# The list of unique tokens of a routed layer, built with one-hot products instead of scatters through memory

**Profile.** How to read it: one execution, slowest core, us unless ns; L and a number is a source line. 1 busy time by engine, 2 the same in 40 slices (tenths; PEclk the granted TensorE clock), 3 DMA queues, 4 the chain that set the end, 5 groups by cost and what they waited for, 6 DMA issues and landing times. The chain is left out here.

```text
span 1325.5 us, 33273 instructions
## 1 busy us (share of the span) xinstructions
PE 1198.8 (90%) x12722; PEld 1021.9 (77%) x12722; DVE 906.3 (68%) x2063; ACT 556.2 (42%) x959; POOL 622.9 (47%) x990
## 2 busy tenths in 40 slices
PE   5899999999999999999999999873899899999993
PEld 4667777777777777777777777663889899999993
DVE  5667677777777778668767777756898755554441
ACT  1234434444444433433443344441545455555550
POOL 4133333333543553444444454443352477775565
PEclk8899999999999999999999999895899999999997
DMA  6001121123322422232223221337887688988651
GB/s 217 24 22 43 50 73 46 45 60 96 109 67 69 131 92 62 90 125 77 88 83 111 88 88 46 100 121 265 289 292 253 209 262 260 325 255 286 230 185 36
DMA packets 84368, 177.93 MB, mean 134 GB/s; under 512 B 16446, under 2 KB 57701, under 8 KB 84208
## 3 DMA queue, kind: packets, MB, share of 16 engines
q1 hardware_dynamic: 70544, 146.93, 34.8%
q0 software_dynamic: 13664, 28.84, 6.0%
HBM read 129.15 MB, written 50.38 MB: 135 GB/s over the span
## 5 line engine op out<-in xcount | busy, mean ns | idle before, releaser
L759 ACT ACTIVATE PT<-round_banks 128x1752 f32<-128x1752 f32 x96 | 156.6, 1631 | 176.7 <-PE round_banks L591 176.7
L876 POOL TENSOR_SCALAR_AFFINE_SELECT PT<-PT 128x512 f32<-128x512 f32 x192 | 117.7, 637 | 209.0 <-ACT PT L759 208.5
L1772 ACT ACTIVATE Gl<-h_ps,W 128x256 f32<-128x256 f32 x264 | 116.0, 474 | 174.1 <-PE h_ps L1682 165.6
L1693 PE MATMUL y_ps<-W,Gl 128*128 128x192 f32 x1056 | 181.2, 326 | 0.0
L1693 PEld LDWEIGHTS y_ps<-W,Gl 128*128 128x128 f32 x1056 | 171.3, 189 | 0.0
L1682 PE MATMUL h_ps<-XH,Wh 128*128 128x256 f32 x528 | 149.2, 300 | 9.7 <-DVE Wl L1841 6.7
L511 PE MATMUL gen<-w_emb,xT 128*128 128x192 f32 (+1 forms) x768 | 141.7, 336 | 7.3 <-DMA ident<-in_ident_dram 7.3
L1682 PE MATMUL h_ps<-XH,Wl 128*128 128x256 f32 x528 | 141.6, 289 | 0.0
L994 DVE TENSOR_TENSOR capped<-round_banks,masks_f 128x1024 f32<-128x1024 f32 x96 | 116.2, 1210 | 31.5 <-PE round_banks L564 31.5
L511 PEld LDWEIGHTS gen<-w_emb,xT 128*128 128x128 f32 (+1 forms) x768 | 118.1, 170 | 15.4 <-DMA ident<-in_ident_dram 7.3
L591 PEld LDWEIGHTS round_banks<-QKT 32*128 32x128 f32 x2304 | 94.8, 187 | 45.6 <-DVE nm L996 25.8
(11 more groups left out here) (273 smaller groups left out, 2448.6 us busy)
## 6 DMA issues: line engine op xcount, KB each, us to landing
W<-in_experts_dram SPq DMA_DIRECT2D x44, 771.0 KB, 5.3
W<-in_experts_dram SPq DMA_DIRECT2D x44, 672.0 KB, 6.4
xT<-in_xT_dram SPq DMA_DIRECT2D x32, 591.0 KB, 4.3
X<-sorted_d SPq DMA_DIRECT2D x35, 450.0 KB, 5.4
stage<-rows_d SPq DMA_DIRECT2D x64, 224.0 KB
rows_d<-xn SPq DMA_DIRECT2D x32, 256.0 KB
rows_d<-h SPq DMA_DIRECT2D x32, 192.0 KB
out_dram<-h SPq DMA_DIRECT2D x32, 192.0 KB
```

What stands on the lines that cost most here:

```text
L759: act.activation(PT[(JG * b + j) % 2][:], R[:, :, 0:438], ACT.Exp, scale=SCALE).then_inc(exps, 1)
L876: pool.affine_select(x[:, :, at:at + P], x[:, :, at:at + P], [[0, GH], [1, P]], ALU.is_ge, 0.0, base=0, channel_multiplier=-1)
L1693: mm = pe.matmul(y_ps[t.par][:, k * D:(k + 1) * D], Gl[t.par][:, f, k * P:(k + 1) * P], W[t.i][:, W2O + f * D:W2O + (f + 1) * D], start=(f ...
L1772: act.activation(Gl[t.par][:, f, :], h_ps[f % 3][:, 0:ROWS], ACT.Gelu, bias=W[t.i][:, B1O + f:B1O + f + 1]).then_inc(g_ready, 1)
```

**Timings so far.**

| | before |
|---|---|
| time, median of 3 runs | 1329.85 us (1329.71 to 1329.9) |
| the profiled execution: its own time, its span | 1327.25 us, 1325.5 us |
| PE busy | 1198.8 us (90%) |
| DVE busy | 906.3 us (68%) |
| POOL busy | 622.9 us (47%) |
| ACT busy | 556.2 us (42%) |
| queue of hardware_dynamic DMA (loads, stores) | 70544 packets, 146.93 MB |
| queue of software_dynamic DMA (gathers, scatters) | 13664 packets, 28.84 MB |

**Reference program.**

```python
pc = softmax(h @ Wsc + bsc); pmax_c = max(pc); route_c = argmax(pc)
dropped = _drop_mask(route_c, pmax_c, capacity)      # rank by pmax_c in the expert >= N / 4
common = _expert_mix(h, route_c, W1c, b1c, W2c, b2c, EC) * scale_c
pu = softmax(h @ Wsu + bsu); route_u = argmax(pu)
unique = _expert_mix(h, route_u, W1u, b1u, W2u, b2u, EU) * scale_u
out = common + dropped[:, None] * unique
```

**Patch.** The list is no longer written to memory. For each column of 128 tokens, VectorE makes two one-hot rows: `here`, which of the 66 halves of a tile the token goes to, and `where`, which of the 128 lanes. GpSimd multiplies `here` by four values of the token (the scale in two parts, the token number in two parts) to `what`, 4 x 66 columns. TensorE multiplies `where` by `what`, and the sum of the 72 products stands in one bank; VectorE copies it to `L`. This is done for four columns a tile in tiles 13 to 30 (TensorE one tile later). The place of each token is counted in tile 12 instead of 11, since it now needs the table of tiles. The scatters, the loads of the list, and the five stores that fill the list in memory at the start are gone.

```diff
-SPREAD = PLACE + 1
+SPREAD = PLACE + 2
+BY = 4
+BATCHES = -(-COLS // BY)
...
-                    sp.wait_ge(nobody_set, 2)
-                    sp.dma_start(list_d[0:ROWS, :].rearrange("(p t) c -> p (t c)", p=P), nobody[:, 0:4]).then_inc(padded, 16)
...
-                    if t.number == FIXED - AHEAD:
-
-                        sp.wait_ge(spread_out, 16 * COLS)
-                    if t.number is not None and FIXED <= t.number + AHEAD < STATIC:
-                        load_list(Tile((t.number + AHEAD) // DEPTH, (t.number + AHEAD) % DEPTH))
...
-                wait_apart(pool, list_in[t.i], t.lists())
+                if t.number == FIXED:
+                    pool.wait_ge(list_ready, 1)
...
+            def point(g):
+                if g == 0:
+                    pool.wait_ge(ranked, 1)
+                if g >= 2:
+                    pool.wait_ge(listed, g - 1)
+                pool.wait_ge(here_ready, g + 1)
+                shape = [P, BY, VALUES, SLOTS]
+                pool.tensor_tensor(what[g % 2][:], here[g % 2][:].rearrange("p c (a s) -> p c a s", a=1).broadcast_to(shape),
+                                   values[:, BY * g:BY * g + BY, :].rearrange("p c (v a) -> p c v a", a=1).broadcast_to(shape),
+                                   ALU.mult).then_inc(what_ready, 1)
...
-                    for c in range(min(BEFORE[t.number], COLS), min(BEFORE[t.number + 1], COLS)):
-                        send_ids(pool, K, list_d, 1, c, spread_out)
+                if t.number is not None and SPREAD <= t.number < SPREAD + BATCHES:
+                    point(t.number - SPREAD)
...
+            def lay(g):
+                pe.wait_ge(where_ready, g + 1)
+                pe.wait_ge(what_ready, g + 1)
+                for k in range(BY):
+                    mm = pe.matmul(of_col[:, 0:VALUES * SLOTS], where[g % 2][:, k, :], what[g % 2][:, k].rearrange("p v s -> p (v s)"),
+                                   start=(g == 0 and k == 0), stop=(g == BATCHES - 1 and k == BY - 1))
+                mm.then_inc(listed, 1)
...
                 if t.number == PLACE:
                     ranks(1, OH[:, 1].rearrange("p e c -> p (e c)"), NX * COLS)
+                if t.number is not None and SPREAD < t.number <= SPREAD + BATCHES:
+                    lay(t.number - SPREAD - 1)
                 if not t.closes:
                     turn(t.next())
...
-                done(dve.tensor_tensor(rk[:], rk[:], by_e(C["base"][:, NX:2 * NX]), ALU.add))
+
+            def split_slots():
+
+                done(dve.tensor_scalar(slot0[:], first[:, NX - 1:2 * NX - 1], float(ROWS), float(ROWS * (EARLY - FIXED)), ALU.mult, ALU.add))
+                done(dve.tensor_tensor(rk[:], rk[:], by_e(slot0[:]), ALU.add))
                 done(dve.tensor_tensor(rk[:], rk[:], OH[:, 1], ALU.mult))
                 done(dve.tensor_reduce(posf[:], over_e(rk[:]), AX.X, ALU.add))
                 done(dve.tensor_scalar(drop[:], drop[:], -AWAY, AWAY, ALU.mult, ALU.add))
-                done(dve.tensor_tensor(K.pos[:, 1, :], posf[:], drop[:], ALU.add))
+                done(dve.tensor_tensor(posf[:], posf[:], drop[:], ALU.add))
+                done(dve.tensor_scalar(upper[:], posf[:], 1.0 / P, -(P - 1) / (2.0 * P), ALU.mult, ALU.add))
+                done(dve.tensor_scalar(upper[:], upper[:], WHOLE, None, ALU.add))
+                done(dve.tensor_scalar(upper[:], upper[:], -WHOLE, None, ALU.add))
+                done(dve.scalar_tensor_tensor(lower[:], upper[:], -float(P), posf[:], ALU.mult, ALU.add))
+                done(dve.tensor_copy(scale_hi[:], K.meta[:, 1, :]))
+                dve.tensor_copy(values[:, :, 0], scale_hi[:])
+                dve.tensor_tensor(values[:, :, 1], K.meta[:, 1, :], scale_hi[:], ALU.subtract)
+                dve.tensor_copy(values[:, :, 2], C["block"])
+                done(dve.tensor_copy(values[:, :, 3], C["place"]))
                 dve.sem_inc(ranked, 1)
+
+            def fill(g):
...
+                dve.tensor_tensor(here[g % 2][:], half, each(upper, SLOTS), ALU.is_equal).then_inc(here_ready, 1)
...
+                dve.tensor_tensor(where[g % 2][:], lanes, each(lower, P), ALU.is_equal).then_inc(where_ready, 1)
+
+            def lists():
+
+                dve.wait_ge(listed, BATCHES)
+                done(dve.tensor_copy(found[:].rearrange("p v s -> p (v s)"), of_col[:, 0:VALUES * SLOTS]))
...
-                done(dve.tensor_scalar(lrow[:, FIXED:TILES], rowf[:], float(ROWS - NX * RN), 0.0, ALU.add, ALU.max))
...
+                if t.number is not None and SPREAD <= t.number < SPREAD + BATCHES:
+                    fill(t.number - SPREAD)
                 if not t.closes:
                     split(t.next(), 0)
...
                 if t.number == PLACE + 1:
                     unique_tiles()
+                    split_slots()
+                if t.number == SPREAD + BATCHES:
+                    lists()
```

More of the change, by code:

```diff
@@ L55 @@
 NOWHERE = 2.0 ** 14
+WHOLE = 1.5 * 2.0 ** 23
 AWAY = 2.0 ** 17
 KTH = CT
+SLOTS = 2 * (TILES - FIXED)
+VALUES = 4
 CONSTS = dict(valid=COLS, ids=COLS, away=COLS, seg=NX * COLS, seg9=NX * UNIT, seg96=NX * FLAT, quarter=4, rank=NX, base=2 * NX,
-              kth=KTH, tile=TILES, rows=TILES, lane=1, one=2 * NX)
+              kth=KTH, tile=TILES, rows=TILES, lane=1, one=2 * NX,
+              lanes=P, half=SLOTS, block=COLS, place=COLS)
 CWIDTH = sum(CONSTS.values())
@@ L126, in __init__ @@
         self.pmax = sb("pmax", [P, COLS, 2])
-        self.meta = sb("meta", [P, 2, COLS, 2])
-        self.pos = sb("pos", [P, 2, COLS], U32)
+        self.meta = sb("meta", [P, 2, COLS])
+        self.pos = sb("pos", [P, COLS], U32)
         self.cnt = sb("cnt", [P, NX])
@@ L179, in place_tiles @@
     done(dve.tensor_tensor(K.lrow[:, lo:hi], tex, C["rows"][:, at], ALU.add))
-def send_ids(pool, K, list_d, kind, c, sent):
-    pool.indirect_dma_start(list_d[:, :], bass.IndirectOffsetOnAxis(K.pos[:, kind, c:c + 1], 0), K.meta[:, kind, c, :],
-                            None, bounds_check=ROWS + NX * RN - 1, oob_is_err=False).then_inc(sent, 16)
 def send_pad(pool, K, sorted_d, half, e, sent):
@@ L204, in prepare @@
     pool.wait_ge(H.pos_ready, n // GROUP + 1)
-    pool.tensor_copy(K.stage[:, half, :, RC], K.meta[:, 0, cs, 0]).then_inc(H.ready, 1)
+    pool.tensor_copy(K.stage[:, half, :, RC], K.meta[:, 0, cs]).then_inc(H.ready, 1)
     pool.tensor_copy(K.stage[:, half, :, RC + 1], K.c["ids"][:, cs]).then_inc(H.ready, 1)
@@ L233, in send_row, with attention @@
 def send_row(pool, K, sorted_d, row, c, sent):
-    pool.indirect_dma_start(sorted_d[:, :], bass.IndirectOffsetOnAxis(K.pos[:, 0, c:c + 1], 0), row,
+    pool.indirect_dma_start(sorted_d[:, :], bass.IndirectOffsetOnAxis(K.pos[:, c:c + 1], 0), row,
                             None, bounds_check=NX * RN - 1, oob_is_err=False).then_inc(sent, 16)
-def attention(nc, block, sem, H, A, K, rows_d, sorted_d, list_d, out):
+def attention(nc, block, sem, H, A, K, rows_d, sorted_d, out):
     ctx = ExitStack()
@@ L304, in attention @@
         x2tT = sb("x2tT", [KC + 1, 2, P])
-        nobody = sb("nobody", [P, RN * 2 // P])
         stage = K.stage
@@ L342, in attention @@
         tails_out = sem("tails_out")
-        nobody_set, padded = sem("nobody_set"), sem("padded")
+        padded = sem("padded")
         z_ready, e_ready, oh_ready, pos_ready = sem("z_ready"), sem("e_ready"), sem("oh_ready"), H.pos_ready
@@ L350, in attention @@
         n_set = 4 + 6 + 2 + 2 + 8 + 3 + 1
-        n_late = 3
+        n_late = 1
         LN1, LN2, LN1T, LN2T = range(4)
@@ L412, in _ @@
                         sp.dma_start(dst[:], A[src]).then_inc(later_in, 16)
-                    sp.wait_ge(nobody_set, 2)
-                    sp.dma_start(list_d[0:ROWS, :].rearrange("(p t) c -> p (t c)", p=P), nobody[:, 0:4]).then_inc(padded, 16)
-                    for e in range(NX):
-                        sp.dma_start(list_d[ROWS + e * RN:ROWS + (e + 1) * RN, :].rearrange("(p t) c -> p (t c)", p=P),
-                                     nobody[:]).then_inc(padded, 16)
                     sp.wait_ge(pad_set, 2)
@@ L473, in _ @@
             sp.wait_ge(tails_out, 192 * NG)
-            sp.wait_ge(padded, 16 * (1 + NX + 2))
+            sp.wait_ge(padded, 16 * 2)
             sp.wait_ge(pos_ready, NG + 2)
@@ L855, in _ @@
             pool.wait_ge(zeroed, 10)
-            pool.memset(nobody[:], 0.0).then_inc(nobody_set, 1)
-            pool.wait_ge(nobody_set, 1)
-            pool.memset(nobody[:].rearrange("p (t c) -> p t c", c=2)[:, :, 1:2], NOWHERE).then_inc(nobody_set, 1)
             for k in range(2):
@@ L1084, in position @@
                 then(dve.reciprocal(mx[:], pmax))
-                dve.tensor_tensor(K.meta[:, :, cols(u), 0].rearrange("p s c -> p c s"), pmax, mx[:], ALU.mult)
+                dve.tensor_tensor(K.meta[:, :, cols(u)].rearrange("p s c -> p c s"), pmax, mx[:], ALU.mult)
                 g = take("RK", u)
@@ L1094, in position @@
```

(70 more changed lines are left out.)

**Forecast.** The prediction took TensorE to bound the expert stage. It added 8.9 us of products and 3.8 us of longer wait, 12.7 us, less about half a microsecond for late loads: 1342 us, range 1335 to 1349.

**After the run.** Change in run time: +0.73%.

The changed kernel takes 1339.38 us (median of 10 runs, 1333.52 to 1343.04) against 1329.36 us (10 runs of the kernel before beside it): a ratio of 1.0073, with a 95% interval of 1.0054 to 1.0093. That is about 10 us, or 7 to 12 us by the interval. The profiled execution took 1341.78 us, with a span of 1340.0 us.

What follows compares the result with a forecast made beforehand.

Steps and rivals of the forecast that it cites:

- the two main terms: TensorE's 72 added products at 8.9 us, and its longer wait at tile 12 at 3.8 us, summing to 12.7 us.
- TensorE sets the pace; what leaves GpSimd's queue and the DMA queues isn't on the path.: Expert stage: TensorE busy 39.66 of 40 us, so its added work lengthens the run; work leaving the other queues saves nothing there.
- 72 products at 0.124 us, 8.9 us.: TensorE, four products of 264 columns in each of 18 tiles: 0.124 us each, 8.9 us for all.
- VectorE's chain in tile 12 grows by about 4 us and lengthens TensorE's wait by 3.8 us.: Tile 12: about fifteen short VectorE operations, moved or new, join the chain TensorE already awaits for 2.88 us.
- The one-hots and GpSimd's product fit in idle time: Batch tiles: VectorE's one-hots (about 1 us per tile) and GpSimd's 1056-element product (some 2.8 us) fit beside other work.
- Half a microsecond for the late loads behind the scatters.: Saving of about half a microsecond, subtracted from the sum, for loads that came late behind the scatters.
- The other side, some 4 us back in the last tiles.: Products slip in where TensorE isn't at peak; quieter queues shorten last tiles by some 4 us: 1326 us; faster by over 0.2%: 0.06.

**Why the prediction was right.**

The main cause of the slowdown is twofold, and both parts are on TensorE's path. First, the 72 one-hot products run in series with the tiles' own: a tile with a batch of four takes 8.43 us instead of 7.94 us, 8.8 us over 18 batches, and with each product done twice it takes 8.92 us. Second, the placing of the tokens stands right behind the table of tiles, in VectorE's queue ahead of the weights that TensorE waits for: that wait grew from 2.88 to 8.95 us, and the clock it left behind cost 2.5 us more. Against this the end of the program became 4.0 us shorter.

The prediction was 1342 us, about 12 us slower than the kernel before (12.7 us added, half a microsecond saved); 1339.4 us was measured, about 10 us slower. The direction and the two main terms were right. That the sum held as well was luck: costs of 5.1 us that it put at nothing (2.6 and 2.5 us, below) were nearly made up for by 4.5 us of savings that it left out or sized too small.

- *TensorE sets the pace; what leaves GpSimd's queue and the DMA queues isn't on the path.* Right for the stretch of tiles: from 1100 to 1140 us TensorE is busy for 39.66 us before and for 40.00 us after.
- *72 products at 0.124 us, 8.9 us.* Right: 0.12 us each, 0.49 us for a batch of four.
- *VectorE's chain in tile 12 grows by about 4 us and lengthens TensorE's wait by 3.8 us.* Right in place, and near in size: 3.45 us. With VectorE's one-hot rows put behind its split of the weights, so that only the placing instructions lay ahead of the weights, the wait was 6.33 us. The placing took 4.3 us with the gap ahead of it, more than forecast, but the table ahead of it was finished 0.85 us earlier against TensorE's products than before the change, which the prediction hadn't foreseen. With the placing moved to the tile behind, the one wait of 8.95 us became two, of 2.11 and 1.46 us.
- *The one-hot rows and GpSimd's product fit in idle time.* This step failed, for one tile of 18. In tile 13, behind the placing, VectorE has no idle time, so its rows (0.95 us) were on the path; and GpSimd's product held up VectorE's split of the weights, which took 2.71 instead of 0.96 us. Together they are 2.62 us of the wait; with the rows moved behind the splits, all 88 splits took 0.96 us or less. In most of the other tiles with a batch the split is also held up, to about 2.04 us, but there TensorE has no idle time and nothing is lost. The Trainium skill's page "SBUF — State Buffer", section "Who interferes with whom", says that a VectorE instruction with two inputs in SBUF contends with a GpSimd instruction that reads SBUF; the same page's section "Summary: rules for kernel authors" says that the second of them to issue is blocked until the first finishes. The trace agrees: the split, with two SBUF inputs, starts 0.37 us after GpSimd's product and ends 0.82 us behind its end.
- *No cost of the clock was in the sum.* It was 2.5 us: the 30 products behind the wait took 6.14 us (1065.98 to 1072.12 us) where they took 3.66 us before (1057.88 to 1061.54 us), most of them 0.21 us apart instead of 0.12 us, with a granted clock of 0.50 against 1.00. The Trainium skill's page "TensorE: Matmul & The Clock Gate", section "What's actually happening", says that TensorE's default state is the throttled one and that activity releases it; the trace agrees: the clock fell while TensorE was idle, was still at 0.50 at the restart, and was back at 1.00 from 1072 us on, after the products had run.
- *Half a microsecond for the late loads behind the scatters.* About 1 us: in two tiles TensorE had waited for the load of the tile's rows (0.34 and 0.21 us), and their steps took 8.50 and 8.37 us, which lost their excess over 7.95 us. That the scatters made these loads late is not shown. The four kernels without the list's scatters have no such wait and the one with 28 scatters put back has four (0.86 to 2.70 us), but the first of the four, at 961.7 us, came before its first scatter, at 983.0 us.
- *The other side, some 4 us back in the last tiles.* The prediction named the amount as part of a case it held unlikely. 4.0 us did come back, and not in the tiles: GpSimd's closing drain, the last instruction of the program, fell from 7.35 to 3.34 us. With 28 scatters put back it took 5.47 us.

With the measured terms: 8.8 + 3.45 + 2.6 + 2.5 - 1.0 - 4.0 = 12.35 us, at the upper edge of the measured difference (7.2 to 12.4 us by its interval). The traces from the first expert tile to the end differ by 14.5 - 2.65 = 11.9 us. That the first tile starts 2.65 us later after the change is not explained: in the four variants of the changed kernel it started at 923.7 to 925.0 us, against 921.6 us in the only trace of the kernel before. The trace of the kernel before is of an execution 2.1 us under its median and that of the changed kernel 2.4 us over, so the starts may differ by chance; whether the change has a part in it stays open.

**What to carry to other kernels.**

Before putting a chain on an engine that is mostly idle, look for the one place where another engine already waits for it: there each operation costs its full time, the helper's work on a third engine can hold it up, and a pacing engine that stops may come back at half its clock. Where a pacing engine has no gaps, count small products at their start-to-start distance and in full; here the lighter queues elsewhere gave back about 1 us among the tiles and 4.0 us at the very end.

A chain that needs a table can be better started one tile after it than right behind it: here that, with the batches a tile later too, brought the slowdown from 0.73% to 0.37%. One-hot rows put behind the split brought it to 0.47%; the two together were not run.

**What the runs showed of the hardware.**

- GpSimd's closing drain depends on the indirect transfers issued long before: 7.35 us with 72 small scatters more, 5.47 us with 28, and 3343 ns in all four kernels without them; the other indirect transfers are the same in all. The last of the 72 had been issued over 100 us before the end (at 1193.6 us of 1325.5 us). It isn't proportional to their number (4.00 us for 72, 2.12 us for 28), and what else it goes by is open.
- A wait of 2.88 us before left the granted clock at 1.00; one of 2.11 us, in the kernel with the chain a tile later, was followed by a fall to 0.50 about 1.5 us after TensorE had started again (its products are 0.12 us apart up to 1060.64 us and 0.21 us from there on). So the length of one wait did not decide it in these two traces.
